# Which engine makes the remainders of the attention weights, and in which slot

## What was changed

All remainders of the weights are made by VectorE, in order of the chunks. Ahead of the first scores VectorE makes chunks 0 to 4 and both halves of the first remainder of hT (GpSimd made one); chunks 5 and 6 are made in slot 0 and one chunk in each of slots 1 to 9. GpSimd makes none, and the split of chunks 14 and 15 into four pieces goes. ScalarE's rounded copies are spread too: two in slot 0 and one in each of slots 1 to 7, where it made three each in slots 0 and 1 and one each in slots 2, 3 and 8. The nine small steps on the modulation gates move from slots 3 to 11 to slots 10 to 18.

```diff
-        weights_lo = [sem("weights_lo_vector"), sem("weights_lo_gpsimd")]
+        weights_lo = sem("weights_lo")
...
-        HI_IN_SLOT = {0: (7, 8, 9), 1: (10, 11, 12), 2: (13,), 3: (14,), 8: (15,)}
-
-        LO_ON = [int(n in (2, 5, 6, 9, 12)) for n in range(len(W_ORDER))]
-        LO_IN_SLOT = {g: HI_IN_SLOT[g] for g in range(3)}
-        LO_PIECE = {**{3 + a: (14, a) for a in range(4)}, **{9 + a: (15, a) for a in range(4)}}
+
+        HI_IN_SLOT = {0: (7, 8), **{g: (8 + g,) for g in range(1, 8)}}
+        LO_IN_SLOT = {0: (5, 6), **{g: (6 + g,) for g in range(1, 10)}}
+        GATE_STEPS_FROM = 10
...
# GpSimd
-                for n in LO_IN_SLOT.get(g, ()):
-                    weight_lo(n)
...
-            pool.wait_ge(ring_freed, USE["ln", 0, 1] + 1)
-            h_lo(1, [1])
-            for n in range(7):
-                weight_lo(n)
...
# ScalarE
-                    act.wait_ge(mods_steps, 1 + len(GATE_STEPS))
+                    act.wait_ge(mods_steps, 5)
...
# VectorE
             def weight_lo(n):
-                if LO_ON[n] == 0:
-                    dve.wait_ge(weights_hi, n + 1)
-                    dve.tensor_tensor(weight_chunk(n, 1), chunk_of(raw, n), weight_chunk(n, 0).bitcast(F32),
-                                      ALU.subtract).then_inc(weights_lo[0], 1)
...
+                dve.wait_ge(weights_hi, n + 1)
+                dve.tensor_tensor(weight_chunk(n, 1), chunk_of(raw, n), weight_chunk(n, 0).bitcast(F32),
+                                  ALU.subtract).then_inc(weights_lo, 1)
...
-                if g in LO_PIECE:
-                    weight_lo_piece(*LO_PIECE[g])
-                if 3 <= g < 3 + len(GATE_STEPS):
-                    gate_step(g - 3)
+                if GATE_STEPS_FROM <= g < GATE_STEPS_FROM + len(GATE_STEPS):
+                    gate_step(g - GATE_STEPS_FROM)
...
             h_lo(1, 0)
-            for n in (1, 3, 4):
-                weight_lo(n)
+            dve.wait_ge(ring_freed, USE["ln", 0, 1] + 1)
+            h_lo(1, 1)
+            weight_lo(1)
+            weight_lo(2)
             lo(("q", 0), [t[:, :] for t in qT], slope_scale(0))
+            weight_lo(3)
             lo(("k", 0), [t[:, :] for t in kT])
+            weight_lo(4)
             lo(("v", 0), [v_part(s, 0) for s in range(2)])
...
# TensorE
-                    semaphore, count = lo_done(CHUNK[w, g // 4])
-                    pe.wait_ge(semaphore, count)
+                    pe.wait_ge(weights_lo, CHUNK[w, g // 4] + 1)
```

More of the change, by code:

```diff
@@ L256, in attention_phase @@
         CHUNK = {use: n for n, use in enumerate(W_ORDER)}
-        HI_IN_SLOT = {0: (7, 8, 9), 1: (10, 11, 12), 2: (13,), 3: (14,), 8: (15,)}
-        LO_ON = [int(n in (2, 5, 6, 9, 12)) for n in range(len(W_ORDER))]
-        LO_IN_SLOT = {g: HI_IN_SLOT[g] for g in range(3)}
-        LO_PIECE = {**{3 + a: (14, a) for a in range(4)}, **{9 + a: (15, a) for a in range(4)}}
+        HI_IN_SLOT = {0: (7, 8), **{g: (8 + g,) for g in range(1, 8)}}
+        LO_IN_SLOT = {0: (5, 6), **{g: (6 + g,) for g in range(1, 10)}}
+        GATE_STEPS_FROM = 10
         GATE_STEPS = [(k, step) for k in (GA, GB) for step in range(4)] + [(CB, 4)]
-        def lo_done(n):
-            return weights_lo[LO_ON[n]], LO_ON[:n + 1].count(LO_ON[n])
         gate_up_stage = [over(f"gate_up_stage{n}", GATE_UP_STAGE_AT[n], [P, 1024])[:, :] for n in range(4)]
@@ L421, in h_lo @@
                                        ALU.subtract).then_inc(hT_ready, 1)
[L423 to L427, removed]
             def gate_up_lo(n):
@@ L572, in weight_lo @@
             def weight_lo(n):
-                if LO_ON[n] == 0:
-                    dve.wait_ge(weights_hi, n + 1)
-                    dve.tensor_tensor(weight_chunk(n, 1), chunk_of(raw, n), weight_chunk(n, 0).bitcast(F32),
-                                      ALU.subtract).then_inc(weights_lo[0], 1)
-            def weight_lo_piece(n, a):
                 dve.wait_ge(weights_hi, n + 1)
[L580 to L583, removed]
+                dve.tensor_tensor(weight_chunk(n, 1), chunk_of(raw, n), weight_chunk(n, 0).bitcast(F32),
+                                  ALU.subtract).then_inc(weights_lo, 1)
             def statistics(count, tiles=range(TT), src=xin):
```

## The computation

```python
mod = (_silu(L0_c) @ L0_wmod).reshape(8, 6, 1, -1)
sa, ca, ga, sb, cb, gb = (mod[:, i] for i in range(6))
h = _layernorm(x) * (1 + ca) + sa
q = (h @ Wq.T).reshape(b, s, 16, 128)        # k and v likewise
scores = einsum('bqhd,bkhd->bhqk', q, k) / sqrt(128)
scores = clip(scores, -1024, 1024) + alibi_and_causal_mask
z = einsum('bhqk,bkhd->bqhd', softmax(scores), v)
x = x + ga * einsum('bqhd,ohd->bqo', z, Wo.reshape(256, 16, 128))
# then layer norm, gated MLP with 2-of-4 selection, second residual
```

## The kernel as it stood

| | |
|---|---|
| time, median of 3 runs | 1585.63 us (1584.87 to 1586.63) |
| the profiled execution | 1580.33 us, span of its trace 1578.3 us |
| PE (TensorE matmul) busy | 1530.7 us, 97% |
| DVE (VectorE) busy | 1310.9 us, 83% |
| ACT (ScalarE) busy | 1132.5 us, 72% |
| POOL (GpSimd) busy | 979.3 us, 62% |
| granted TensorE clock, 0 to 20 us | 1.00 |
| granted TensorE clock, 20 to 35 us | 0.89 |
| granted TensorE clock, 35 to 48 us | 0.76 |
| granted TensorE clock, 48 to 59 us | 0.81 |
| granted TensorE clock, each 11 us stretch from 59 to 213 us | 1.00 |

### Profiler output for the unedited kernel

How to read it: one execution, slowest core, us unless ns; L and a number is a source line. 1 busy time by engine, 2 the same in 40 slices (tenths; PEclk the granted TensorE clock), 3 DMA queues, 4 the chain that set the end, 5 groups by cost and what they waited for, 6 DMA issues and landing times. The chain is left out here.

```text
span 1578.3 us, 25677 instructions
## 1 busy us (share of the span) xinstructions
PE 1530.7 (97%) x8368; PEld 1333.7 (84%) x8368; DVE 1310.9 (83%) x2813; ACT 1132.5 (72%) x2517; POOL 979.3 (62%) x1220
## 2 busy tenths in 40 slices
PE   6899999999999999999999999999999889999997
PEld 5788888888888888888888888888888767888885
DVE  7788888888888888888888888888888748788876
ACT  5777787777777877777787778777777755555552
POOL 5566766776676667666766676677666734444454
PEclk9999999999999999999999999999999999999998
DMA  8454555456554645465555546554655630111100
GB/s 285 82 82 85 92 119 88 88 88 123 96 92 88 114 87 93 86 124 94 90 108 93 94 91 119 95 88 87 128 91 102 137 101 27 41 40 54 40 14 27
DMA packets 457013, 144.81 MB, mean 92 GB/s; under 512 B 435376, under 2 KB 447664, under 8 KB 456880
## 3 DMA queue, kind: packets, MB, share of 16 engines
q1 hardware_dynamic: 456880, 143.18, 46.5%
HBM read 25.70 MB, written 8.39 MB: 22 GB/s over the span
## 5 line engine op out<-in xcount | busy, mean ns | idle before, releaser
L406 POOL TENSOR_TENSOR half_lo<-probs,half_hi 128x512 f16<-128x512 f32 (+3 forms) x512 | 500.2, 1008 | 17.2 <-DMA turned_lo<-half_lo 15.3
L400 POOL TENSOR_SCALAR probs<-probs,row_inv 128x512 f32<-128x512 f32 (+3 forms) x512 | 265.6, 539 | 389.2 <-DVE row_inv L705 389.2
L509 ACT ACTIVATE probs<-probs,neg_max 128x512 f32<-128x512 f32 (+3 forms) x512 | 284.9, 557 | 273.0 <-DVE neg_max L702 272.4
L702 DVE CUSTOM_DVE_ANT_0 probs<-probs,key_rel 128x512 f32<-128x512 f32 (+3 forms) x512 | 270.4, 547 | 55.9 <-DVE probs L696 1.2
L696 DVE TENSOR_SCALAR probs<-ring 128x512 f32<-128x512 f32 (+1 forms) x384 | 227.3, 592 | 5.3 <-POOL half_lo L406 3.3
L476 ACT CAST half_hi<-probs 128x512 f16<-128x512 f32 (+3 forms) x512 | 207.7, 458 | 3.2 <-DMA turned_hi<-half_hi 1.6
L482 ACT ACTIVATE pT_hi<-turned_hi 128x1664 fp32r<-128x1664 f16 x128 | 204.4, 1597 | 2.0 <-DMA turned_hi<-half_hi 2.0
L1056 POOL TENSOR_TENSOR kept_lo<-hid,kept_hi 128x512 fp32r<-128x512 f32 x64 | 106.8, 1697 | 148.6 <-ACT kept_hi L1120 148.6
L683 DVE TENSOR_SCALAR pT_lo<-turned_lo 128x1664 fp32r<-128x1664 f16 x128 | 175.6, 1372 | 4.1 <-DMA turned_lo<-half_lo 3.9
L787 PE MATMUL ring<-kT_hi,qT_hi 128*128 128x512 f32 (+3 forms) x512 | 168.1, 328 | 6.2 <-DVE kT_lo L669 5.7
L860 PE MATMUL ring<-pT_lo,v_hi 128*128 128x512 f32 (+3 forms) x512 | 166.3, 325 | 0.0
(11 more groups left out here) (166 smaller groups left out, 4076.7 us busy)
## 6 DMA issues: line engine op xcount, KB each, us to landing
xin<-x SPq DMA_DIRECT2D x8, 512.0 KB, 4.7
out<-y_out SPq DMA_DIRECT2D x8, 512.0 KB, 2.9
attn_T<-out_T SPq DMA_DIRECT2D x7, 512.0 KB, 3.9
x<-x SPq DMA_DIRECT2D x7, 512.0 KB, 4.0
attn_in<-attn_T SPq DMA_DIRECT2D x7, 512.0 KB, 5.2
wq_raw<-wqT SPq DMA_DIRECT2D x4, 512.0 KB, 9.4
wk_raw<-wkT SPq DMA_DIRECT2D x4, 512.0 KB, 9.9
wv_raw<-wvT SPq DMA_DIRECT2D x4, 512.0 KB, 10.4
```

The source lines that it names most:

```text
L400: pool.tensor_scalar(blk, blk, row_inv[:, n:n + 1], PROB_SCALE, ALU.mult, ALU.mult).then_inc(probs_ready, 1)
L406: pool.tensor_tensor(half[1][:, cols], probs[:, AREA[i]:AREA[i] + WIDTH[i]], half[0][:, cols], ALU.subtract).then_inc(half_lo_ready, 1)
L509: act.activation(blk, blk, ACT.Exp, bias=neg_max[:, i:i + 1], scale=-1.0, accum_out=row_sum[:, n:n + 1]).then_inc(exp_done, 1)
L702: dve.tensor_tensor_reduce(blk, blk, key_rel[:, S - WIDTH[i]:S], -SLOPE[h], 3e38, ALU.add, ALU.min, neg_max[:, i:i + 1]).then_inc(max_read ...
```

## On the chip

About level: a run takes 0.31% less time than it did.

| | before | after |
|---|---|---|
| time, median of 11 runs each | 1585.09 us (1582.79 to 1587.10) | 1580.04 us (1578.17 to 1583.48) |
| ratio after/before | | 0.9969, 95% interval 0.9959 to 0.9980 |
| the profiled execution, span of its trace | 1580.33 us, 1578.3 us | 1578.47 us, 1576.5 us |
| VectorE busy | 1310.9 us | 1311.2 us |
| GpSimd busy | 979.3 us | 966.9 us |

The kernel is 5.05 us faster, 0.31%; by the interval 3.2 to 6.5 us. VectorE is as busy as before, although it makes five more chunks.

What follows compares the result with a forecast made beforehand. VectorE's chain, not TensorE, was taken to set the pace of the first ten slots. Gains of 9.3 us, less 2.6 us of added work and 1.2 us, gave about -5.5 us: 1580.1 us, range 1576.0 to 1583.8.

Steps and rivals of the forecast that it cites:

- How VectorE sets the pace: First ten head slots: TensorE waits for kT_lo, VectorE's last work before the next scores, so VectorE's chain sets the pace.
- The waits: Slots 1 to 3: VectorE's waits for ScalarE's rounded copy, 0.95, 1.26 and 1.25 us, go.
- The sum of the gains: Slots 0 to 3: shorter masked maxima, waits gone and one chunk fewer in slot 1, together 9.3 us.
- nothing ahead of the first scores: Ahead of the first scores: VectorE gets two more chunks, each faster without GpSimd beside it; no gain or loss counted.
- Half of the added work: Slots 3 to 9: whole chunks add 5.2 us of VectorE work; 2.6 us shows, as TensorE is nearly the limit.
- Another 1.2 us: Shortened slots: 1.2 us taken off because TensorE or ScalarE will end some of them.
- the hold-ups: First masked maxima of slots 0 to 2, slowed while GpSimd subtracts: 1.8, 1.4 and 1.4 us go.
- The way to a slower kernel: Slots 1 to 3 held by TensorE's reduced early clock: only 1.8 us gained, 5.2 us added, 1589 us; slower chance 0.06.

## Afterwards

### Why the prediction was right, and where it was not

**The main cause.** The kernel is 5.05 us faster because VectorE's chain of work, which sets the pace of the first slots, got shorter by what it had been held up and kept waiting: in slot 4 the reciprocal that VectorE makes once per slot starts 9.1 us earlier (69.90 against 79.03 us). 4.5 us of that are the first masked maxima of slots 0 to 2 (2.49, 2.05 and 2.05 us, then 0.69, 0.69 and 0.72 us), which had stood still while GpSimd subtracted a weight chunk; 3.5 us are three waits for ScalarE's copies (0.95, 1.26 and 1.25 us); 1.2 us is a chunk that left slot 1. Whole chunks in slots 4 to 9 then took back 4.0 us net. With GpSimd subtractions of that size put back alone into the changed kernel, slot 3 came 5.3 us later and the kernel took 1583.61 us instead of 1580.04 us; with the waits put back alone it took 1589.72 us. The traces carry 5.9 us at slot 15, which agrees with the 5.05 us between the medians (3.2 to 6.5 us by the interval).

**How the hold-up reads.** The three long maxima of the kernel before end about 0.55 us after GpSimd's subtraction does: 25.38 + 2.49 = 27.87 us against 24.92 + 2.40 = 27.32 us in slot 0. A maximum reads two tiles in SBUF, the scores and the key positions. The clipping ahead of these maxima, which reads one tile, from PSUM, took 0.68 us in slots 1 and 2 with GpSimd's subtraction running beside it from start to end, as elsewhere. With the subtraction put back into the changed kernel, a maximum that had begun 0.14 us ahead of GpSimd took 0.73 us, and the next one, 1.3 us behind GpSimd's start, 1.92 us. The Trainium skill, page "SBUF — State Buffer", section "Who interferes with whom", says that a VectorE instruction with two SBUF inputs contends with a GpSimd instruction that reads SBUF, that one with a single SBUF input or none does not outside certain modes, and that the order of issue decides who waits. The trace agrees in these three points.

**How VectorE sets the pace: right in effect, misread in one step.** The forecast said that TensorE waits for the remainder of k (kT_lo), the last thing VectorE does before the next scores. TensorE does wait for it, 2.02 us in slot 0 of the kernel before, but it isn't the last thing:

```profile
32.59 0.69 DVE L669 TENSOR_TENSOR kT_lo<-ring,kT_hi 128x512 fp32r<-128x512 f32 x1 [0.43 <-ACT kT_hi L459]
33.34 0.79 PE L787 MATMUL ring<-kT_hi,qT_hi 128*128 128x512 f32 x1 [2.02 <-DVE kT_lo L669]
...
36.19 1.69 DVE L575 TENSOR_TENSOR wk_lo<-wk_raw,wk_hi 128x1024 fp32r<-128x1024 f32 x1
37.80 0.68 DVE L696 TENSOR_SCALAR probs<-ring 128x512 f32<-128x512 f32 x1
```

Behind kT_lo VectorE still makes v's remainder and the chunks, and when it takes up the new scores at 37.80 us it waits for nothing; TensorE had begun them at 33.34 us. So a chunk holds up the next slot through the order of VectorE's own work, and not through TensorE's wait for kT_lo, which ends before the chunk begins.

**The waits, forecast as 0.95, 1.26 and 1.25 us that would go: right.** In the changed kernel no remainder in the slots waits for ScalarE's copy. With the copies put back into the slots of their remainders, each remainder waited 0.95 to 1.26 us again, slot 10 came 10.3 us later, and the kernel took 1589.72 us. The forecast named the right reason: the remainders run two chunks behind the copies. With the copies back in the slots where the kernel before had them, no wait returned and the periods of slots 1 to 4 stayed the same to within 0.02 us.

**The sum of the gains, forecast as 9.3 us: slightly low, for the right terms.** The difference at slot 4 is 9.13 us, and it already bears the dearer chunk of slot 3, 1.35 us in place of 0.43 us. Without that 0.92 us it is about 10 us. The forecast had counted nothing ahead of the first scores (VectorE took them up 0.25 us earlier; it makes one more chunk there, not two as the forecast said, and the second half of hT's remainder) and nothing for a wait of 0.24 us and for remainders stretched to 1.69 us in slot 0.

**Half of the added work was to show, 2.6 of 5.2 us, because TensorE was nearly the limit: mis-sized, and close by luck.** All of it showed. The stretches from slot 4 to slot 10 and from slot 10 to slot 14, before and then after (us; PE, PEld, DVE, ACT, POOL busy with instructions in brackets, granted clock, DMA share, GB/s):

```profile
79.03:137.88 58.85, 58.05 (x321) 49.76 (x320) 51.07 (x127) 44.49 (x104) 38.20 (x52) 1.00 0.51 86
137.88:176.57 38.69, 38.40 (x219) 33.08 (x218) 33.49 (x78) 29.04 (x69) 27.15 (x36) 1.00 0.48 84
69.90:132.74 62.84, 60.99 (x329) 50.82 (x328) 55.05 (x123) 47.27 (x107) 43.31 (x52) 1.00 0.49 83
132.74:169.77 37.03, 36.73 (x214) 32.38 (x213) 31.85 (x77) 29.03 (x69) 27.43 (x36) 1.00 0.48 86
```

VectorE's busy time rose by 3.98 us in the first stretch, which got 3.99 us longer, and fell by 1.64 us in the second, which got 1.66 us shorter. With slot 3's 0.92 us, 0.92 + 3.99 = 4.9 us were paid by slot 10 and 1.66 us came back, 3.2 us net. That this is not 5.2 us is mostly due to a move that the forecast put at nothing: the change also takes the small steps on the gates out of slots 3 to 9, and in the kernel before six of them, 2.2 us of VectorE, lay in the first stretch. With the remainders of the last six chunks left out, the stretch from slot 4 to slot 10 got 5.5 us shorter and the kernel took 1574.24 us: at a whole chunk a slot VectorE, not TensorE, sets the pace.

**Another 1.2 us were taken off because TensorE or ScalarE would end some of the shortened slots: wrong.** No such loss is to be seen; the gross gain came whole, and at slot 14 the changed kernel is 6.8 us ahead, not the 5.5 us of the forecast. Something else took about as much: a step on the gates, moved by the change from slots 3 to 11 to slots 10 to 18, falls into slot 14 and delays the next masked maximum until just after GpSimd has begun another subtraction (177.53 against 177.36 us). The maximum then takes 1.66 us and the slot 11.91 us. With the step kept out of slot 14 the maximum took 0.72 us and the slot 10.90 us. So the forecast total of 1580.1 us has its main terms, the hold-ups and the waits, for the right reasons, but that it met the measured 1580.04 us to 0.1 us is luck: the gain was 0.7 us too small, the price 0.6 us too small, the 1.2 us had another cause, and the difference of the medians is known only to within 1.7 us.

**The way to a slower kernel, TensorE at its reduced clock holding slots 1 to 3: it did not happen, though the clock did fall.** Busy times by stretch of the changed kernel (us; PE, PEld, DVE, ACT, POOL busy with instructions in brackets, granted clock, DMA share, GB/s):

```profile
38.00:43.00 5.00, 2.21 (x14) 2.02 (x15) 3.58 (x10) 4.92 (x14) 3.54 (x6) 0.77 0.32 44
43.00:48.00 5.00, 5.00 (x19) 4.52 (x19) 4.71 (x9) 2.98 (x4) 3.29 (x3) 0.54 0.54 102
```

TensorE, busy for 2.21 of 5 us at first, is granted 0.54 of full speed in the next 5 us, close to the lower level of 1.2 GHz. The period around it is still 10.22 us against 13.73 us before: VectorE had its scores in time and worked almost without a gap (4.71 of 5 us). From 48 to 59 us the changed kernel is granted 1.00, where the kernel before had 0.81.

**Taking GpSimd off pays little by itself.** With only the three chunks that GpSimd subtracted beside slots 0 to 2 given to VectorE in the kernel before, the maxima were short, but slot 3 gained 1.0 us where the whole change gained 8.7 us. The kernel took 1583.18 us against 1585.88 us of before beside it (0.5 to 3.8 us by the interval); the traces show 1.0 us of that at slot 15. Most of the gain comes together with the order of the remainders, which leaves VectorE fewer chunks in slots 0 to 2 and none that it must wait for.

### What to carry to other kernels

Ask first which engine's chain sets the pace of a stretch: where VectorE's chain did, an idle microsecond of VectorE cost 0.9 to 1.0 us of the slot, a subtraction of GpSimd cost up to what it still had to run when VectorE came, and each whole chunk of remainders about 0.9 us of its slot (5.5 us for six). From slot 4 to slot 14 VectorE's busy time and the time of the slots moved by the same amounts (3.98 and 3.99 us, -1.64 and -1.66 us), so there every piece of its work has to be counted, the small steps too. Moving work from GpSimd to VectorE mostly trades a hold-up for work of about the same length (1.0 us gained at slot 3); the gain comes when the work is also moved behind what it waits for and out of the slots that are longest. When spreading small steps over slots, look at what they push against: a step of 0.4 us in the wrong slot cost 1.0 us here.

### What was not expected

**The order of two instructions decides 0.9 us at each change of a batch.** In slots 31, 47, 63, 79, 95 and 111 the period is mostly near 11.04 or near 11.95 us, in the kernel before and in the changed one. Slot 78, where the next batch's hT is split, shows why, in the timelines (VectorE, then GpSimd). Before, period of slot 79 11.05 us:

```profile
791.69 0.95 DVE L678 TENSOR_TENSOR hT_lo<-h_full,hT_hi 128x512 fp32r<-128x512 f32 x1
...
792.06 1.74 POOL L420 TENSOR_TENSOR hT_lo<-h_full,hT_hi 128x512 fp32r<-128x512 f32 x1
```

After, period of slot 79 11.95 us:

```profile
786.65 1.81 DVE L654 TENSOR_TENSOR hT_lo<-h_full,hT_hi 128x512 fp32r<-128x512 f32 x1
...
786.62 1.28 POOL L413 TENSOR_TENSOR hT_lo<-h_full,hT_hi 128x512 fp32r<-128x512 f32 x1
```

Both engines subtract a half of hT_lo. Where VectorE comes first it takes 0.95 us and GpSimd 1.74 us; where GpSimd is 0.03 us ahead, VectorE takes 1.81 us, and the slot, whose pace VectorE sets, is 0.9 us longer. The periods of slots 63, 79, 95 and 111 follow this order in both traces. In slot 31 of the changed kernel it is the masked maximum that comes 0.21 us behind GpSimd's hT_lo and takes 1.63 us, as in slot 15. The profiled execution of before has one long slot among these six (63, 11.96 us) and one in between (47, 11.50 us), the profiled one of after has four (31, 63, 79 and 95). Over the six slots that is 2.3 us, nearly all that the changed kernel loses between slot 15 (-5.92 us) and slot 127 (-3.55 us). With the 1.7 us behind slot 127, which no run here explains, this pair of traces ends only 1.9 us apart, while the medians of 11 runs are 5.05 us apart. Whether the change makes the long order more frequent was not settled; slot 31 alone lasts 11.5 to 12.0 us in all six traces of the changed kernel and its variants, and 11.0 us in the two of the kernel before and its variant.

**The same race can fall the other way on GpSimd.** Behind VectorE's chunks GpSimd's four remainders of the probabilities take 4.8 to 5.0 us in the changed kernel's slots 0 to 2, where the kernel before had 3.8 to 4.1 us. In the run that kept the gate step out of slot 14 they took 3.86 us in slot 2; there VectorE's widening of the turned probabilities took 1.65 us instead of 1.02 us, and the period of slot 3 was 11.23 us instead of 10.26 us. What decides there which engine yields was not tried.
